# Patch tiles 2 to 4 of a vision tower's embedding in three rounded passes, with layer norm read from PSUM

## The chip, the cores and the metric

One core of a Trainium2 chip runs the whole program. The metric is the device time of one execution in microseconds, lower is better; several executions give a median.

## The reference, cut to what matters

Sixteen images of 3 x 96 x 96 become 37 rows each (36 patches of 16 x 16 x 3 = 768 values, and a class token), 592 tokens of 256 features. Attention over 16 heads and a mixture of eight experts follow.

```python
def reference(x, ...):
    patches = _patchify(x)                                   # (16, 36, 768)
    proj = jnp.einsum('bnk,dk->bnd', patches, W) + b         # 256 features
    h = jnp.concatenate([cls, proj], axis=1) + pos_embedding # (16, 37, 256)
    h = h + attention(layernorm(h), Wq, bq, Wk, bk, Wv, bv, Wo, bo)   # 16 heads of 64
    h = h + experts(layernorm(h), router_w, router_b, w1, b1, w2, b2) # 8 experts, top 2, capacity 93 here
    return h
```

## The kernel before

The 592 tokens are cut into five tiles of 128 (the last has 80), numbered 0 to 4 in the code. The 768 patch values are six chunks of 128 (`PC`). Every engine has its own hand-written program, and runs it strictly in order; engines meet through semaphores.

Start. SP and ScalarE's DMA queue send tile 0 and the embedding weights `wT` in six chunks each, in turn; SP then sends patch tiles 1 to 4, the constants behind tile 2, the weights of V, Q, K and the output, and small vectors (L277 to L297). TensorE runs five products of zeros as a warm-up (L985) and then `embed(t)` (L909): six plain f32 products per tile, each of which the profile shows as two records. `add_rows(t)` (L920) adds position, bias and class rows through a selection matrix, and signals `patch_mm`.

Layer norm of tile t. ScalarE copies the sum from its PSUM bank to `h_sb` (L461). VectorE takes moments (`moments`, L610) and ScalarE the standard deviation (`std_of`, L435); VectorE's `normalise` (L617) writes `ln_sb`. TensorE transposes it (`transpose_ln`, L926), ScalarE copies the transpose rounded to f32r (`lnT_hi`, L440) and VectorE subtracts for the rest (`lnT_low`, L630). Between these VectorE makes the masks and two constants in bf16 (L650 to L656).

Rounded products. V, Q and K are made in three passes each, high by high, high by low and low by high, out of f32r parts. ScalarE rounds the weights in twelve pieces of 512 columns (`weight_high`, L450; the first four are V's) and GpSimd subtracts for the low parts (L347). TensorE's `project_v(t)` (L944) makes both halves of 512 values of one tile, VectorE adds the bias into `v_rows` (L664), and SP moves these rows to the layout by images (L303), 20 moves. Then 17 of the 32 units of Q and K follow (`project_qk`, L961), and from L1153 on the attention steps. The experts' weights are loaded by SP as TensorE's counts free their places.

Of the kernel before, what the change touches and what calls it, by code (L numbers as in the profile page):

```python
# [10 lines left out]
D = 256  # L11
DC = D // 128
PATCH_IN = CHANNELS * PATCH * PATCH
PC = PATCH_IN // 128
# [9 lines left out]
NT = len(TILES)  # L24
# [5 lines left out]
BIG = 2.0 ** 126  # L30
WARM_UP = 5

# [10 lines left out]
def build(nc, patches, wT, emb, emb_sel, consts, wq, wk, wv, bqk, bv, wo, bo, rw, rb, w1, b1, w2, b2, sums, out):  # L43
# [3 lines left out]
    with ctx:  # L47
# [39 lines left out]
        patches_sb = sb("patches_sb", [128, NT, PC, 128], f32, r_patch)  # L87
        wT_sb = sb("wT_sb", [128, PC, D], f32, r_patch + 4 * NT * PC * 128)
        v_rows = sb("v_rows", [128, NT, 1024], f32, r_patch)
        v_sb = sb("v_sb", [W3, len(AT), 1024], f32, r_v)  # L90
# [90 lines left out]
        def sems(names):  # L181
# [3 lines left out]
            "const_in emb_in bv_in bqk_in wo_in bo_in router_in b1_in b2_in")  # L185
        wT_in = [sem(f"wT_in{c}") for c in range(PC)]
        patch0_in = [sem(f"patch0_in{c}") for c in range(PC)]
        emb_hi_ready, emb_ready, sel_ready, sqrt_table, exp_table = sems("emb_hi_ready emb_ready sel_ready sqrt_table exp_table")
# [5 lines left out]
        sums_in = [sem(f"sums_in{i}") for i in range(3)]  # L194
        v_grouped = sem("v_grouped")

# [81 lines left out]
        def _(sp):  # L278
            for c in range(PC):
                if c % 2:  # L280
                    sp.dma_start(patches_sb[:, 0, c, :], patches[:, 0, c, :]).then_inc(patch0_in[c], 16)
                else:
                    sp.dma_start(wT_sb[:, c, :], wT[:, c, :]).then_inc(wT_in[c], 16)
            for t in range(1, NT):
# [55 lines left out]
        def _(pool):  # L340
# [83 lines left out]
        def _(act):  # L424
            for c in range(PC):
                if c % 2:
                    act.dma_start(wT_sb[:, c, :], wT[:, c, :]).then_inc(wT_in[c], 16)
                else:
                    act.dma_start(patches_sb[:, 0, c, :], patches[:, 0, c, :]).then_inc(patch0_in[c], 16)
            act.dma_start(emb_sb[:, :], emb).then_inc(emb_in, 16)  # L430
# [25 lines left out]
            act.wait_ge(emb_in, 32)  # L456
            act.activation(sel_r[:, :], sel_sb[:, :], ACT.Copy).then_inc(sel_ready, 1)
            act.wait_ge(const_in, 16)
            for t, (s, n) in enumerate(TILES):
                act.wait_ge(patch_mm, t + 1)  # L460
                act.activation(h_sb[0:n, t, :], bank[EMBED_BANKS[t]][0:n, 0:D], ACT.Copy).then_inc(h_ready, 1)  # L461
                std_of(t)
                if t >= 2:
                    copy_lnT(t - 2)
                if t == 2:
                    for k in range(V_PIECES // 2):
                        weight_high(k)
                if t == 3:
                    for k in range(V_PIECES // 2, V_PIECES):
                        weight_high(k)  # L470
            copy_lnT(NT - 2)
            weight_high(V_PIECES)
            weight_high(V_PIECES + 1)
            copy_lnT(NT - 1)
            for k in range(V_PIECES + 2, len(W_PIECES)):
# [133 lines left out]
        def _(dve):  # L609
            def moments(i):  # L610
                t = i % NT
                n = TILES[t][1]
                dve.bn_stats(stats[0:n, i, :], h_sb[0:n, t, :]).then_inc(stats_ready, 1)
                dve.wait_ge(stats_ready, i + 1)
                dve.bn_aggr(mean_var[0:n, i, :], stats[0:n, i, :]).then_inc(mv_ready, 1)

            def normalise(i):  # L617
                t = i % NT
                n = TILES[t][1]
                dve.wait_ge(std_ready, i + 1)  # L620
# [6 lines left out]
                dve.tensor_scalar(ln_sb[0:n, i % 3, :], h_sb[0:n, t, :], mean_var[0:n, i, 0:1],  # L627
                                  rstd[0:n, i:i + 1], ALU.subtract, ALU.mult).then_inc(ln_ready, 1)
# [7 lines left out]

            dve.memset(zeros_bf[:, :], 0.0).then_inc(zeros_ready, 1)
            dve.wait_ge(emb_in, 32)
            dve.tensor_copy(emb_hi[:, :], emb_sb[:, :]).then_inc(emb_hi_ready, 1)
# [3 lines left out]
            for t in range(NT):  # L643
                dve.wait_ge(h_ready, t + 1)
                moments(t)
                if t >= 2:
                    lnT_low(t - 2)
                normalise(t)
                if t == 1:
                    dve.wait_ge(const_in, 16)  # L650
                    for j in range(4):
                        dve.tensor_copy(maskR[:, j, :], const_sb[:, C_MR:C_MR + W3]).then_inc(bf_ready, 1)
                    dve.tensor_copy(maskL[:, :], const_sb[:, C_ML:C_ML + W3]).then_inc(bf_ready, 1)
                    dve.tensor_copy(ones_bf[:, :], ones).then_inc(bf_ready, 1)
                    dve.tensor_copy(gate_parts[:, :, 2 * EXPERTS:PARTS], token_no).then_inc(token_no_ready, 1)
                    dve.tensor_copy(upto_bf[:, :], const_sb[:, C_TRI:C_TRI + 128]).then_inc(bf_ready, 1)  # L656
            lnT_low(NT - 2)

            dve.wait_ge(bv_in, 16)
            for u in range(2 * NT):  # L660
                t, half = u // 2, u % 2
                n = TILES[t][1]
# [243 lines left out]
        def _(pe):  # L906
            mm = pe.matmul

            def embed(t):  # L909
# [33 lines left out]

            def project_v(t):  # L944
                s, n = TILES[t]
                pe.wait_ge(lnT_lo_ready, t + 1)
                for half in range(2):
                    u = 2 * t + half
                    cols = slice(half * 512, (half + 1) * 512)
                    if t == 0:  # L950
                        pe.wait_ge(w_lo_ready, (half + 1) * V_PIECES // 2)
                    if u >= 3:
                        pe.wait_ge(v_ready, u - 2)
                    for c in range(DC):
                        parts = ((lnT_hi, w_hi[:, 2, c, cols]), (lnT_hi, wv_lo[:, c, cols]), (lnT_lo, w_hi[:, 2, c, cols]))
                        for k, (x, w) in enumerate(parts):
                            last = mm(bank[V_BANKS[u % 3]][0:n, :], x[:, c, s:s + n], w,  # L957
                                      start=c == 0 and k == 0, stop=c == DC - 1 and k == 2)
                    last.then_inc(v_mm, 1)

# [191 lines left out]
            for step in range(NG):  # L1152
                if step == 0:  # L1153
                    project_qk(late_unit(0, 0))
                    pe.wait_ge(bf_ready, 7)
                    pe.wait_ge(v_ready, 2 * NT)
# [188 lines left out]
```

## Time and profile before

| | us |
|---|---|
| median of 3 runs | 197.41 |
| lowest and highest | 197.29, 199.84 |
| the profiled execution | 197.26 |
| its span, first to last instruction | 195.0 |
| mean granted TensorE clock | 0.996 |

The profile is one execution. Busy times are by engine: PE is TensorE, PEld its weight loads, DVE is VectorE, ACT is ScalarE, POOL is GpSimd, SP is SyncE. Names that end in q are the queue side of an engine. "L918" is a line of the kernel. Row starts are microseconds from the start of the span. The ends of matmul rows are modelled, so consecutive rows can overlap; starts are the safer number.

### The profile page before, as it was taken

To read this page: it belongs to the slowest core of one execution; us is meant where nothing else is said; L and a number is where in the kernel's file an instruction comes from. 1 tells how busy PE (TensorE), PEld (TensorE's weight loads), DVE (VectorE), ACT (ScalarE), POOL (GpSimd) and SP (SyncE) were. 2 spreads that over 40 slices of the span, in tenths; PEclk is the share of its full clock that TensorE was granted. 3 is DMA by queue.
4 is the path that set the end of the run, shared out by engine and by line. 5 is a ranking of instruction groups with operands and counts; after the bars stand their busy time and mean duration, and the time that the engine had idled before them with its cause. 6 is when DMAs were issued, how large, how long until landed. Compare 5 with 4: busy or idle time off the path is not lost.

```text
span 195.0 us, 4262 instructions
## 1 busy us (share of the span) xinstructions
PE 183.6 (94%) x1586; PEld 164.5 (84%) x1586; DVE 114.7 (59%) x286; ACT 106.6 (55%) x369; POOL 79.4 (41%) x77
## 2 busy tenths in 40 slices
PE   7699999999998999888899999999999999999991
PEld 3387688799887888776789999999989999999991
DVE  0037874520164777777749768986466656555643
ACT  0234575066587445678886432833857657665700
POOL 1000889399013333163452032304032775397700
PEclk9999999999999999999999999999999999999998
DMA  5999916748400000292100029999007999521333
GB/s 142 326 409 409 362 50 193 172 112 281 152 2 3 0 3 0 44 387 72 74 18 5 0 73 358 309 385 296 3 0 233 244 385 348 150 24 20 44 104 124
DMA packets 19356, 30.81 MB, mean 158 GB/s; under 512 B 1758, under 2 KB 15029, under 8 KB 19243
## 3 DMA queue, kind: packets, MB, share of 16 engines
q1 hardware_dynamic: 17696, 29.22, 45.3%
q0 software_dynamic: 672, 0.59, 2.4%
q10 hardware_dynamic: 968, 0.72, 1.4%
q8 instruction: 13, 0.21, 0.5%
q14 instruction: 7, 0.06, 0.1%
HBM read 26.31 MB, written 1.80 MB: 144 GB/s over the span
## 4 chain that ended last, share of the span: by engine, by line
PE 75%; ACT 10%; DVE 8%; DMA 3%; issue 2%; SPq 1%; DVEq 0%; ACTq 0%
PE bank L1233 15%; PE bank L980 13%; PE bank L1249 12%; ACT e_sb L494 8%; PE bank L1078 8%; PE bank L957 7%; PE bank L1119 4%; PE bank L1059 3%; DMA patches_sb<-patches 3%; PE bank L1044 2%; DVE ln_sb L627 2%; DVE neg_max L681 2%; PE bank L918 1%; PE bank L1032 1%; PE bank L1101 1%
## 5 line engine op out<-in xcount | busy, mean ns | idle before, releaser
L494 ACT ACTIVATE e_sb<-bank,neg_max 111x111 f32<-111x111 f32 (+1 forms) x96 | 31.6, 352 | 17.2 <-DVE neg_max L681 16.3
L371 POOL TENSOR_TENSOR e_sb<-e_sb,row_inv 111x444 f32<-111x444 f32 (+1 forms) x24 | 20.0, 844 | 38.9 <-DVE row_inv L700 38.8
L1233 PE MATMUL bank<-xe_sb,w 128*128 128x93 f32 x256 | 29.8, 275 | 0.0
L1233 PEld LDWEIGHTS bank<-xe_sb,w 128*128 128x128 f32 x256 | 29.2, 192 | 0.0
L403 POOL TENSOR_TENSOR w_lo<-w,w_hi 128x1024 fp32r<-128x1024 f32 x8 | 21.6, 2704 | 12.2 <-ACT w_hi L547 6.5
L980 PE MATMUL bank<-lnT_hi,w_hi 128*128 128x296 f32 x64 | 20.7, 324 | 1.2 <-DVE qT_sb L714 0.9
L547 ACT ACTIVATE w_hi<-w 128x1024 fp32r<-128x1024 f32 x16 | 16.0, 1050 | 8.8 <-PE bank L1249 8.8
L494 ACT ACTIVATION_READ_ACCUMULATOR e_sb<-bank,neg_max 111x1 f32 (+1 forms) x96 | 20.7, 216 | 0.0
L586 ACT ACTIVATE bank<-bank,b_sb 128x93 f32<-128x93 f32 x64 | 15.8, 312 | 6.8 <-PE bank L1233 6.8
L980 PE MATMUL bank<-lnT_hi,wqk_lo 128*128 128x296 f32 x64 | 19.2, 300 | 0.0
L980 PE MATMUL bank<-lnT_lo,w_hi 128*128 128x296 f32 x64 | 19.0, 297 | 0.0
L1249 PE MATMUL bank<-w_hi,hidden_hi 128*93 128x256 f32 x64 | 18.4, 287 | 0.0
L1249 PE MATMUL bank<-w_lo,hidden_hi 128*93 128x256 f32 x64 | 18.0, 281 | 0.0
L1249 PE MATMUL bank<-w_hi,hidden_lo 128*93 128x256 f32 x64 | 18.0, 281 | 0.0
L918 PE MATMUL bank<-wT_sb,patches_sb 128*128 128x256 f32 (+1 forms) x60 | 15.5, 405 | 1.6 <-DMA wT_sb<-wT 0.9
L413 POOL DMA_INDIRECT sums<-y_sb,row_at x6 | 10.4, 1726 | 15.8 <-DMA sums<-y_sb,row_at 7.9
L918 PEld LDWEIGHTS bank<-wT_sb,patches_sb 128*128 128x128 f32 (+1 forms) x60 | 10.7, 190 | 6.0 <-DMA patches_sb<-patches 4.1
L980 PEld LDWEIGHTS bank<-lnT_hi,w_hi 128*128 128x128 f32 x64 | 12.0, 188 | 2.8 <-DVE qT_sb L714 1.2
L860 DVE CAST hidden_hi<-bank 128x372 fp32r<-128x372 f32 x16 | 8.7, 545 | 9.4 <-ACT bank L586 9.4
L691 DVE COPY eT_sb<-bank 111x444 f32<-111x444 f32 (+1 forms) x24 | 12.6, 559 | 1.2 <-PE bank L1044 1.2
L681 DVE TENSOR_REDUCE neg_max<-bank 111x4 f32<-111x444 f32 (+1 forms) x24 | 12.8, 556 | 0.7 <-PE bank L1032 0.5
L1059 PE MATMUL bank<-eT_sb,v_sb 111*64 111x111 f32 (+1 forms) x192 | 11.2, 257 | 2.0 <-DVE oT_lo L706 2.0
(148 smaller groups left out, 430.5 us busy)
## 6 DMA issues: line engine op xcount, KB each, us to landing
w<-w SPq DMA_DIRECT2D x16, 1024.0 KB, 7.7
patches_sb<-patches SPq DMA_DIRECT2D x4, 384.0 KB, 6.9
w_raw<-wv SPq DMA_DIRECT2D x1, 1024.0 KB, 9.4
w_raw<-wq SPq DMA_DIRECT2D x1, 1024.0 KB, 12.2
w_raw<-wk SPq DMA_DIRECT2D x1, 1024.0 KB, 14.2
wo_sb<-wo SPq DMA_DIRECT2D x1, 1024.0 KB, 16.6
b_sb<-b SPq DMA_DIRECT2D x1, 744.0 KB
bv_sb<-bv SPq DMA_DIRECT2D x1, 512.0 KB, 10.1
```

The source lines that it names most:

```text
L371: pool.tensor_tensor(e, e, row_inv[0:n, g % 2, b, :].unsqueeze(2).to_broadcast([n, 4, n]), ALU.mult).then_inc(norm_ready, 1)
L403: pool.tensor_tensor(w2_lo[e][:, cs, :], w2_sb[e][:, cs, :], w2_hi[e % 2][:, cs, :].bitcast(f32), ALU.subtract).then_inc(w2_lo1_ready, 1)
L494: act.activation(e_sb[0:n, g % 2, b, j, 0:n], score_bank(g, b)[0:n, j * W3:j * W3 + n], ACT.Exp, bias=neg_max[0:n, g % 2, b, j:j + 1], acc ...
L547: act.activation(w2_hi[e % 2][:, cs, :], w2_sb[e][:, cs, :], ACT.Copy).then_inc(w2_hi_ready, 1)
L586: act.activation(bank[HIDDEN_BANKS[q]][:, k * CAP:(k + 1) * CAP], bank[UP_BANKS[q]][:, k * CAP:(k + 1) * CAP], ACT.Gelu, bias=b1_sb[:, e, ...
L681: dve.tensor_reduce(neg_max[0:n, g % 2, b, :], score_bank(g, b)[0:n, 0:4 * W3].rearrange("p (j n) -> p j n", j=4)[:, :, 0:n], AX.X, ALU.ma ...
L918: mm(dst, patches_sb[:, t, c, 0:n], wT_sb[:, c, :], start=c == 0, stop=False)
L980: last = mm(dst, w, x[:, c, tokens], start=c == 0 and k == 0, stop=c == DC - 1 and k == 2)
L1059: last = mm(bank[OUT_BANK][64 * b:64 * b + 64, j * W3:j * W3 + n], v_sb[0:n, a, head * HD:(head + 1) * HD], eT_sb[0:n, g % 2, b, j, 0:n], ...
L1078: last = mm(bank[WO_BANKS[t]][0:n, 0:D], x, w[:, c, :], start=c == 0 and k == 0, stop=c == PAIRS - 1 and k == 2)
L1233: last = mm(bank[UP_BANKS[q]][:, k * CAP:(k + 1) * CAP], w1_sb[e][:, c, hc * 128:(hc + 1) * 128], xe_sb[:, c, e, :], start=c == 0, stop=c ...
L1249: last = mm(bank[DOWN_BANKS[e % 2]][0:CAP, 0:D], x, w[:, c, :], start=c == 0 and k == 0, stop=c == HC - 1 and k == 2)
```

## The change

Patch tiles 2, 3 and 4 (`SPLIT = 2`) are multiplied in three rounded passes. ScalarE rounds the patches to f32r, GpSimd subtracts for the low part, VectorE makes both parts of the weights. Tiles 0 and 1 stay plain f32. Tile 0 and the weights arrive in two halves each, tile 0 on SP's queue, the weights on ScalarE's. Moments and normalisation of the first layer norm read the PSUM bank; the copy to `h_sb` comes later and waits for `ln_ready`. V is made in units (tile, half) in the order (0,0), (1,0), (0,1), (1,1), then by tile. The masks go from VectorE to ScalarE, the warm-up has eight products instead of five.

```diff
-WARM_UP = 5
+WARM_UP = 8
+SPLIT = 2
+        split_hi = sb("split_hi", [128, NT - SPLIT, PC, 128], f32r, r_qk)
+        split_lo, wT_hi, wT_lo = ...   # behind it, in the region of qT_sb and kT_sb
+        V_ORDER = [(0, 0), (1, 0), (0, 1), (1, 1)] + [(t, half) for t in range(2, NT) for half in range(2)]
@@ sync
-            for c in range(PC):
-                ... (chunks of patches_sb and wT_sb in turn)
+            for i in range(2):
+                cs = slice(i * PC // 2, (i + 1) * PC // 2)
+                sp.dma_start(patches_sb[:, 0, cs, :], patches[:, 0, cs, :]).then_inc(patch0_in[i], 16)
             for t, a, first_row, end_row in V_MOVES:
-                sp.wait_ge(v_ready, 2 * (t + 1))
+                sp.wait_ge(v_ready, V_ORDER.index((t, 1)) + 1)
@@ gpsimd, ahead of the pieces of the weights
+            for t in range(SPLIT, NT):
+                pool.wait_ge(split_hi_ready, t - SPLIT + 1)
+                pool.tensor_tensor(split_lo[:, t - SPLIT, :, :], patches_sb[:, t, :, :],
+                                   split_hi[:, t - SPLIT, :, :].bitcast(f32), ALU.subtract).then_inc(split_lo_ready, 1)
             for t, (s, n) in enumerate(TILES):
-                pool.wait_ge(ln_ready, t + 1)
+                pool.wait_ge(h_ready, t + 1)
@@ scalar
+            for i in range(2):
+                cs = slice(i * PC // 2, (i + 1) * PC // 2)
+                act.dma_start(wT_sb[:, cs, :], wT[:, cs, :]).then_inc(wT_in[i], 16)
-            for t, (s, n) in enumerate(TILES):
-                act.wait_ge(patch_mm, t + 1)
-                act.activation(h_sb[0:n, t, :], bank[EMBED_BANKS[t]][0:n, 0:D], ACT.Copy).then_inc(h_ready, 1)
-                std_of(t)
-                if t >= 2:
-                    copy_lnT(t - 2)
-                if t == 2:
-                    for k in range(V_PIECES // 2):
-                        weight_high(k)
-                ...
+            def copy_h(t):
+                act.wait_ge(ln_ready, t + 1)
+                act.activation(h_sb[0:n, t, :], bank[EMBED_BANKS[t]][0:n, 0:D], ACT.Copy).then_inc(h_ready, 1)
+            def high_patches(t):
+                act.wait_ge(patches_in[t], 16)
+                act.activation(split_hi[:, t - SPLIT, :, :], patches_sb[:, t, :, :], ACT.Copy).then_inc(split_hi_ready, 1)
+            high_patches(2)
+            high_patches(3)
             act.wait_ge(const_in, 16)
+            std_of(0)
+            high_patches(4)
+            std_of(1)
+            copy_h(0)
+            copy_h(1)
+            std_of(2)
+            copy_lnT(0)
+            for k in range(V_PIECES):
+                weight_high(k)
+            copy_h(2)
+            std_of(3)
+            copy_lnT(1)
             weight_high(V_PIECES)
+            std_of(4)
+            copy_lnT(2)
+            copy_lnT(3)
             weight_high(V_PIECES + 1)
+            copy_h(3)
+            copy_h(4)
+            copy_lnT(4)
+            ... (maskR in one operation, maskL, ones_bf, upto_bf, gate_parts, by ACT.Copy)
@@ vector
-                dve.bn_stats(stats[0:n, i, :], h_sb[0:n, t, :]).then_inc(stats_ready, 1)
+                src = bank[EMBED_BANKS[t]][0:n, 0:D] if i < NT else h_sb[0:n, t, :]
+                dve.bn_stats(stats[0:n, i, :], src).then_inc(stats_ready, 1)
     (normalise reads the same src)
+            for i in range(2):
+                cs = slice(i * PC // 2, (i + 1) * PC // 2)
+                dve.wait_ge(wT_in[i], 16)
+                dve.tensor_copy(wT_hi[:, cs, :], wT_sb[:, cs, :]).then_inc(wT_hi_ready, 1)
+                dve.wait_ge(wT_hi_ready, i + 1)
+                dve.tensor_tensor(wT_lo[:, cs, :], wT_sb[:, cs, :], wT_hi[:, cs, :].bitcast(f32), ALU.subtract)
             for t in range(NT):
-                dve.wait_ge(h_ready, t + 1)
+                dve.wait_ge(patch_mm, t + 1)
-                if t == 1:
-                    ... (masks and constants)
@@ tensor, embed(t)
                 for c in range(PC):
-                    if t == 0:
-                        pe.wait_ge(patch0_in[c], 16)
-                        pe.wait_ge(wT_in[c], 16)
-                    mm(dst, patches_sb[:, t, c, 0:n], wT_sb[:, c, :], start=c == 0, stop=False)
+                    ... (the same, in halves, and only for t < SPLIT)
+                if t >= SPLIT:
+                    pe.wait_ge(split_hi_ready, t - SPLIT + 1)
+                    pe.wait_ge(wT_lo_ready, 2)
+                    for c in range(PC):
+                        mm(dst, hi[:, c, :], wT_hi[:, c, :], start=c == 0, stop=False)
+                        mm(dst, hi[:, c, :], wT_lo[:, c, :], start=False, stop=False)
+                    pe.wait_ge(split_lo_ready, t - SPLIT + 1)
+                    for c in range(PC):
+                        mm(dst, lo[:, c, :], wT_hi[:, c, :], start=False, stop=False)
@@ tensor, behind the embedding
             project_v(0)
+            project_v(1)
             transpose_ln(NT - 1)
-            for t in range(1, NT):
-                project_v(t)
+            for u in range(2, len(V_ORDER)):
+                project_v(u)      # one unit (tile, half) of V_ORDER
```

## Rows read from the trace of the kernel before

**Rows 1.** The page: an engine's busy time, and the chain's shares by engine.
```profile
PE 183.6 (94%) x1586; PEld 164.5 (84%) x1586; DVE 114.7 (59%) x286; ACT 106.6 (55%) x369; POOL 79.4 (41%) x77
PE 75%; ACT 10%; DVE 8%; DMA 3%; issue 2%; SPq 1%; DVEq 0%; ACTq 0%
```
**Rows 2.** The chain in order of time: start us, us, what.
```profile
16.32 0.51 DVE maskR L652 x4
...
27.03 11.12 PE bank L957 x48
38.15 14.82 PE bank L980 x108
...
61.39 0.59 PE bank L1059 x16
```
**Rows 3.** Timeline, TensorE until V: start us, us, engine, line, tiles, count, idle before.
```profile
3.43 2.05 PE L918 MATMUL bank<-wT_sb,patches_sb 128*128 128x256 f32 x4
6.33 2.26 PE L918 MATMUL bank<-wT_sb,patches_sb 128*128 128x256 f32 x8 [0.85 <-DMA wT_sb<-wT]
...
7.46 0.73 PEld L918 LDWEIGHTS bank<-wT_sb,patches_sb 128*128 128x128 f32 x4 [0.39 <-DMA patches_sb<-patches]
9.38 2.86 PE L918 MATMUL bank<-wT_sb,patches_sb 128*128 128x256 f32 x12 [0.78 <-DMA patches_sb<-patches]
12.83 2.86 PE L918 MATMUL bank<-wT_sb,patches_sb 128*128 128x256 f32 x12
16.32 2.75 PE L918 MATMUL bank<-wT_sb,patches_sb 128*128 128x256 f32 x12
19.71 2.75 PE L918 MATMUL bank<-wT_sb,patches_sb 128*80 128x256 f32 x12
22.79 0.44 PE L939 MATMUL bank<-const_sb,ln_sb 128*128 128x128 f32 x2
23.87 0.48 PE L957 MATMUL bank<-w_hi,lnT_hi 128*128 128x512 f32 x1
```
**Rows 4.** Timeline, the layer norm of tile 0, and GpSimd beside that of tile 3.
```profile
12.77 0.38 ACT L461 ACTIVATE h_sb<-bank 128x256 f32<-128x256 f32 x1 [2.15 <-PE bank L924]
...
13.86 0.29 ACT L438 ACTIVATE std<-mean_var,const_sb 128x1 f32<-128x1 f32 x1 [0.71 <-DVE mean_var L615]
...
14.39 0.41 DVE L627 TENSOR_SCALAR ln_sb<-h_sb,mean_var,rstd 128x256 f32<-128x256 f32 x1
22.18 1.45 DVE L627 TENSOR_SCALAR ln_sb<-h_sb,mean_var,rstd 128x256 f32<-128x256 f32 x1
22.21 2.56 POOL L353 TENSOR_TENSOR wv_lo<-w_raw,w_hi 128x512 fp32r<-128x512 f32 x2 [0.62 <-ACT w_hi L454]
25.63 10.09 POOL L353 TENSOR_TENSOR wqk_lo<-w_raw,w_hi 128x512 fp32r<-128x512 f32 x8 [0.86 <-ACT w_hi L454]
```
**Rows 5.** Stretches: busy time of five engines, granted clock, DMA share, GB/s.
```profile
2.00:6.00 4.00, 3.48 (x8) 1.47 (x6) 0.00 (x0) 1.39 (x2) 0.00 (x0) 1.00 0.89 236
6.00:8.00 2.00, 1.66 (x7) 1.00 (x7) 0.00 (x0) 0.10 (x1) 0.00 (x0) 1.00 1.08 381
8.00:10.00 2.00, 1.22 (x6) 0.77 (x6) 0.08 (x1) 0.08 (x1) 0.00 (x0) 1.00 1.02 329
10.00:14.00 4.00, 4.00 (x20) 3.21 (x19) 1.23 (x4) 1.14 (x3) 0.00 (x0) 1.00 1.04 410
```
**Rows 6.** The chain again, at the output projection, and a weight load from the page.
```profile
98.08 3.08 PE bank L1078 x24
...
109.99 2.84 PE bank L1078 x24
...
L980 PEld LDWEIGHTS bank<-lnT_hi,w_hi 128*128 128x128 f32 x64 | 12.0, 188 | 2.8 <-DVE qT_sb L714 1.2
```
**Rows 7.** The page and the timeline: GpSimd on 1024 columns, ScalarE on 512.
```profile
L403 POOL TENSOR_TENSOR w_lo<-w,w_hi 128x1024 fp32r<-128x1024 f32 x8 | 21.6, 2704 | 12.2 <-ACT w_hi L547 6.5
...
27.79 2.70 ACT L454 ACTIVATE w_hi<-w_raw 128x512 fp32r<-128x512 f32 x5
```

More of the change, by code:

```diff
@@ L88, in build @@
         wT_sb = sb("wT_sb", [128, PC, D], f32, r_patch + 4 * NT * PC * 128)
+        split_hi = sb("split_hi", [128, NT - SPLIT, PC, 128], f32r, r_qk)
+        split_lo = sb("split_lo", [128, NT - SPLIT, PC, 128], f32r, r_qk + 4 * (NT - SPLIT) * PC * 128)
+        wT_hi = sb("wT_hi", [128, PC, D], f32r, r_qk + 8 * (NT - SPLIT) * PC * 128)
+        wT_lo = sb("wT_lo", [128, PC, D], f32r, r_qk + 8 * (NT - SPLIT) * PC * 128 + 4 * PC * D)
         v_rows = sb("v_rows", [128, NT, 1024], f32, r_patch)
@@ L185, in build @@
             "const_in emb_in bv_in bqk_in wo_in bo_in router_in b1_in b2_in")
-        wT_in = [sem(f"wT_in{c}") for c in range(PC)]
-        patch0_in = [sem(f"patch0_in{c}") for c in range(PC)]
+        wT_in = [sem(f"wT_in{i}") for i in range(2)]
+        patch0_in = [sem(f"patch0_in{i}") for i in range(2)]
         emb_hi_ready, emb_ready, sel_ready, sqrt_table, exp_table = sems("emb_hi_ready emb_ready sel_ready sqrt_table exp_table")
@@ L424, in _ @@
         def _(act):
[L425 to L429, printed above, removed]
+            for i in range(2):
+                cs = slice(i * PC // 2, (i + 1) * PC // 2)
+                act.dma_start(wT_sb[:, cs, :], wT[:, cs, :]).then_inc(wT_in[i], 16)
             act.dma_start(emb_sb[:, :], emb).then_inc(emb_in, 16)
@@ new lines, in _ @@
+            copy_h(4)
+            copy_lnT(4)
+            act.activation(maskR[:, :, :], const_sb[:, C_MR:C_MR + W3].unsqueeze(1).to_broadcast([128, 4, W3]),
+                           ACT.Copy).then_inc(bf_ready, 1)
+            act.activation(maskL[:, :], const_sb[:, C_ML:C_ML + W3], ACT.Copy).then_inc(bf_ready, 1)
+            act.activation(ones_bf[:, :], ones, ACT.Copy).then_inc(bf_ready, 1)
+            act.activation(upto_bf[:, :], const_sb[:, C_TRI:C_TRI + 128], ACT.Copy).then_inc(bf_ready, 1)
@@ L475, in _ @@
+            act.activation(gate_parts[:, :, 2 * EXPERTS:PARTS], token_no, ACT.Copy).then_inc(token_no_ready, 1)
             for k in range(V_PIECES + 2, len(W_PIECES)):
@@ L637, in _ @@
             dve.memset(zeros_bf[:, :], 0.0).then_inc(zeros_ready, 1)
+            for i in range(2):
[3 more added lines that the diff above has]
+                dve.wait_ge(wT_hi_ready, i + 1)
+                dve.tensor_tensor(wT_lo[:, cs, :], wT_sb[:, cs, :], wT_hi[:, cs, :].bitcast(f32), ALU.subtract)\
+                   .then_inc(wT_lo_ready, 1)
             dve.wait_ge(emb_in, 32)
@@ L648, in _ @@
                 normalise(t)
-                if t == 1:
[L650 to L656, printed above, removed]
             lnT_low(NT - 2)
             dve.wait_ge(bv_in, 16)
-            for u in range(2 * NT):
-                t, half = u // 2, u % 2
+            for u, (t, half) in enumerate(V_ORDER):
                 n = TILES[t][1]
@@ L914, in embed @@
                 for c in range(PC):
-                    if t == 0:
-                        pe.wait_ge(patch0_in[c], 16)
-                        pe.wait_ge(wT_in[c], 16)
-                    mm(dst, patches_sb[:, t, c, 0:n], wT_sb[:, c, :], start=c == 0, stop=False)
+                    if t == 0 and c % (PC // 2) == 0:
+                        pe.wait_ge(patch0_in[c // (PC // 2)], 16)
+                        pe.wait_ge(wT_in[c // (PC // 2)], 16)
+                    if t < SPLIT:
+                        mm(dst, patches_sb[:, t, c, 0:n], wT_sb[:, c, :], start=c == 0, stop=False)
+                if t >= SPLIT:
+                    pe.wait_ge(split_hi_ready, t - SPLIT + 1)
+                    pe.wait_ge(wT_lo_ready, 2)
+                    hi, lo = split_hi[:, t - SPLIT, :, 0:n], split_lo[:, t - SPLIT, :, 0:n]
+                    for c in range(PC):
[4 more added lines that the diff above has]
+                        mm(dst, lo[:, c, :], wT_hi[:, c, :], start=False, stop=False)
             def add_rows(t):
@@ L941, in transpose_ln, with project_v @@
                 last.then_inc(ln_T, 1)
-            def project_v(t):
+            def project_v(u):
+                t, half = V_ORDER[u]
                 s, n = TILES[t]
                 pe.wait_ge(lnT_lo_ready, t + 1)
[L947 to L959, printed above, removed]
+                cols = slice(half * 512, (half + 1) * 512)
+                if t < 2:
+                    pe.wait_ge(w_lo_ready, (half + 1) * V_PIECES // 2)
+                if u >= 3:
+                    pe.wait_ge(v_ready, u - 2)
+                for c in range(DC):
+                    parts = ((lnT_hi, w_hi[:, 2, c, cols]), (lnT_hi, wv_lo[:, c, cols]), (lnT_lo, w_hi[:, 2, c, cols]))
+                    for k, (x, w) in enumerate(parts):
+                        last = mm(bank[V_BANKS[u % 3]][0:n, :], x[:, c, s:s + n], w,
+                                  start=c == 0 and k == 0, stop=c == DC - 1 and k == 2)
+                last.then_inc(v_mm, 1)
             def project_qk(u):
@@ L1154, in _ @@
                     project_qk(late_unit(0, 0))
-                    pe.wait_ge(bf_ready, 7)
+                    pe.wait_ge(bf_ready, 4)
                     pe.wait_ge(v_ready, 2 * NT)
```

16 lines of the change are left out of this document (5 added, 11 removed).

## The prediction

> **What bounds the kernel now.** I read the page first: TensorE is busy 94% of the span and carries 75% of the chain that ended last, while the transfers hold 3% of that chain [rows 1]. So a change to the front of the kernel pays only by as much as it moves the moment from which TensorE never rests again. The chain in order of time shows that moment [rows 2]: once the V products run (L957), 48 of them fill 11.12 us and 108 passes of Q and K (L980) 14.82, back to back until 53.0. Everything behind is released by TensorE's own progress (the expert loads of SP wait for its counts), so I expect it to move rigidly. Two moments matter, both in the timeline [rows 3]: S, the start of tile 1's products, which wait for their transfer until 9.38, and V, the first V product, 23.87, thus S + 14.49.
>
> The timeline splits the 14.49: tile 1 and the rows of tiles 0 and 1 take 3.45 (9.38 to 12.83); tile 2 3.49 (to 16.32); tile 3 3.39 (to 19.71); tile 4 3.33 (to the end of the transposes of 22.79, 23.04, of 0.44 less the overlap); a stall of 0.64 for the normalised rows; 0.19 for the transposes up to V [rows 3]. One tile is 12 passes in 2.86 us, 0.238 each: every f32 product of 256 columns is two records.
>
> The stall has a source of its own. The subtract-multiply of layer norm lasts 0.41 us at 14.39 and 1.45 at 22.18, just where a GpSimd subtraction starts (22.21) [rows 4]; it happens for tiles 2 and 3. The Trainium skill, SBUF — State Buffer, "SBUF: two separate sides", says that a VectorE operation in a mode with two SBUF ports and a GpSimd operation exclude each other for a whole instruction. By that rule the trace agrees (1.45 against 0.41), and the PSUM source of the changed kernel would be free of it; the sum below takes only the undisturbed row.
>
> **The change, part by part.**
>
> Transfers: 12 pieces of 64 and 128 KB for tile 0 and the weights become four halves, and tile 1 is issued behind two transfers of its queue rather than six. What must land first is 0.79 + 0.39 = 1.18 MB. The core moved a mean of 236 GB/s in 2 to 6 us, 381 in 6 to 8, 329 in 8 to 10 and 410 from then on [rows 5]: 1.18 MB by 6.6, used at 7.46 (0.86 later) [rows 3]; 1.70 MB, with tile 1 and the small row tables, by 7.95, used at 9.38 (1.4 later). With a third of the transfers, each row of them longer, the early pace lies between 236 and 410. At 410 from 2.0 on, 1.18 MB are there at 4.9 and usable at 5.8; at 236 at 7.0 and 7.9. I take 330, nearer to the later rate since the small pieces are gone: 5.6, usable at 6.4. Tile 0's second half is then 6 x 0.238 = 1.43 more: 7.85. Tile 1 (1.64 MB) comes at 7.5 at the full rate, at 8.15 at 330. S = 7.9, bounds 7.4 and 9.4 (nothing won): 1.5 us earlier. The first half is wanted only when the eight warm-up products end: five, from about 1.2, were over at 3.43 [rows 3], so eight at about 4.8; it hides.
>
> TensorE: tiles 2 to 4 go from 12 passes to 18 single-record ones. The nearest row is the output projection, also three rounded parts of 256 columns with 128 rows: 24 in 2.84 to 3.08 [rows 6], 0.118 to 0.128 each; at 0.124 the 18 take 2.23 instead of 2.86, so 0.63 less, 1.9 for three tiles (bounds 1.5 and 2.2). Without the stall, TensorE alone would reach V at S + 3.45 + 3.49 + 3.39 + 3.33 - 1.9 + 0.2 = S + 12.0.
>
> ScalarE's roundings of tiles 2 to 4: 512 columns are 0.54 apart (2.70 for five) [rows 7], so 768 about 0.83. By the same account of bytes (2.10, 2.87 and 3.26 MB, and 1.4 us) tiles 2, 3 and 4 land now at 10.5, 12.6 and 13.5; with the earlier bytes I expect 9.2, 11.1 and 12.1. Tile 2 is rounded at 10.0 and is wanted at S + 3.45 = 11.4. Tile 3 stands ahead of the first standard deviation in ScalarE's order: done 11.95, where the deviation wants 11.9. Tile 4: done 13.0, before the second. They just fit. GpSimd's three subtractions: 1.26 for 512 (10.09 for eight) [rows 4] and 2.70 for 1024 [rows 7], so 2.0 for 768: done 12.1, 14.1 and 16.1; the low passes want them at 12.8, 15.6 and 18.3 (twelve passes, 1.5, are ahead of them). The first has 0.7 us of cover; without it TensorE waits the difference. VectorE rounds and subtracts the weights in two halves of 768 columns: even at the pace of its 256-column operation (0.41 [rows 4], so at most 1.2 each) the last two end at 6.4 + 2.4 and what is left of the first half, some 10, ahead of 11.4; it hides.
>
> Layer norm from PSUM takes the copy (0.38 [rows 4]) out of the line of each tile; a PSUM read of VectorE in this place is not in the trace of before; bounds are nothing and 0.1 per operation (512 columns are the nearest, but of two inputs), and I take 0.04 each, two per tile. The mask casts (0.51 us of VectorE for four at 16.32 [rows 2], and four small ones behind) go to ScalarE behind the embedding, as about 1.3 us, covered by the V products.
>
> The line through ScalarE and VectorE decides. The counts of tile 0 come at S + 3.4 (12.77 in the row of the copy). One tile needs, from the end of the copy at 13.15 to the end of the subtract-multiply at 14.80, 1.65 [rows 4] (deviation from 13.86, subtract-multiply from 14.39), 1.7 with the PSUM surcharge: tile 0 done S + 5.1, tile 1 S + 6.75, moments of tile 2 S + 7.5. Then ScalarE in order: deviation 2 and a transpose copy to S + 8.0, four weight pieces 4 x 0.55 to S + 10.2, copy of tile 2 to 10.5, deviation 3 and the next copy to S + 11.0. VectorE: lower part 0.4, reciprocal 0.17, subtract-multiply 0.45, to S + 12.1; transposes, V at S + 12.3. That is 0.3 behind TensorE's own S + 12.0, so the four weight pieces are the next to be late. Against S + 14.49 it is 2.2 us. V's weights must land by S + 8.0 = 15.9: by the account of bytes (4.31 MB) they land now at 14.7 + 1.4 = 16.1, and with the bytes earlier at about 14.8: covered.
>
> Behind V: first low weight pieces at 16.5 + 2 x 1.26 = 19.0, wanted at 20.2; the fourth at 21.6, wanted at 23.0 by the halves-first order. GpSimd's eight Q and K pieces end near 33.4, the first four by 28.2, before Q and K begin at 34.5. Nothing is late there by these rows. SP's moves of V tile 0 wait for the third unit instead of the second, 1.4 us; the first use of moved V is at 61.4 [rows 2], which hides it. GpSimd's addition to the residual now waits for the copy, which ends 20 us before its place in GpSimd's order.
>
> **Sum:** 1.5 + 2.2 = 3.7 us. The profiled execution took 197.26 for a span of 195.0; the median is 197.41. 197.4 - 3.7 = 193.7.
>
> **The rivals.**
>
> The fast end: full transfer rate (S = 7.4) and a ScalarE line that is no later than TensorE (S + 12.0): V at 19.4, 4.5 us, 192.9. For it speaks that four large transfers replace twelve; against it the slack of nothing in the ScalarE line. Anything beyond 3.95 us is over 2%: chance 0.38 with what lies between.
>
> The transfers do not come earlier: the 236 GB/s of 2 to 6 us aren't due to small pieces, or the weights' halves share the engines with tiles 1 and 2. S = 9.4, V = 21.7, 195.2. Chance 0.17. The same if patch tiles 3 and 4 keep their present landing (12.6 and 13.5) while S falls: deviation 1 waits for the rounding of tile 4, 14.3 rather than 13.7, V 0.6 later, 194.3; it lies within the forecast.
>
> The gain is lost behind V: the three new GpSimd subtractions (6 us) push its Q and K pieces so late that TensorE waits there. They would have to cost 2.7 each, as for 1024 columns, and weight pieces 6 to 11 to be held up by ScalarE's masks as well; up to all is lost, 197.4. Now its last piece is done at 35.7 (25.63 + 10.09) [rows 4] and wanted by the last early unit, 16 units of 6 x 0.137 (14.82 for 108) = 0.82 us behind 38.15, at 51.3 [rows 2]. Chance 0.04.
>
> Slower: TensorE's clock. The passes between 3.43 and 5.48 take 0.51 us, those from 9.38 on 0.238 [rows 3], the lower and the higher level, though the granted clock reads 1.00 throughout [rows 5]. If the wait of a microsecond or more between the two halves keeps the engine at the lower level (1.2 GHz) for half of tile 0 and tile 1, that is 18 x 0.27 = 4.9 us more than forecast, 198.6. It decides once more than 14 passes run slow. Against it: the engine sat idle from 5.48 to 6.33 already and came back fast, and eight warm-up products now cover to 4.8. Chance 0.03. Passes bound by the loading of 128 columns (188 ns each) would take 18 x 0.188 = 3.4 a tile, 3.5 us more than forecast for three, 197.2; but the output projection loads as much and takes 0.124 a pass [rows 6], 0.01.
>
> **How the numbers follow.** The forecast and what lies about it within 2%, 0.37; fast end 0.38; late transfers 0.17; lost behind V 0.04; clock or loading 0.04. Faster by over 2% (below 193.5, about what a measurement of this kernel can tell from no change) 0.38, within 2% 0.58, slower 0.04. The range runs from 192.8 (fast end) to 195.8, past the case of late transfers.
>
> **What would show it.** Right: tile 1's products start near 7.9, V at S + 12.3, VectorE's subtract-multiply 0.45 throughout, the 18 passes 2.2 us, V to Q and K unbroken. Wrong: a gap ahead of the low passes of tile 2 (GpSimd), the first deviation waiting for ScalarE's rounding of tile 3, TensorE waiting at L957 for low weight pieces, or S still above 9.

## The result, and the profile after

| | before | after |
|---|---|---|
| median, us | 197.78 | 195.90 |
| lowest to highest | 197.29 to 199.84 | 195.73 to 196.00 |
| profiled execution | 197.26 | 196.00 |
| its span | 195.0 | 194.2 |
| start of tile 1's products (S) | 9.38 | 10.55 |
| start of tile 0's rows | 12.16 | 13.24 |
| first V product (V) | 23.87 | 22.90 |

"Rows" are the products of `add_rows`, which close a tile. The median before is now of four executions, against three in the part ahead of the prediction. The ratio of after to before is 0.9921, 95% interval 0.9894 to 0.9947; this ratio and those below compare fast executions, so they are not exactly the quotient of two medians. The kernel is faster by 0.8%, less than 2%. The forecast was 193.7 with a range to 195.8, and 195.9 lies just outside; of the 3.7 us, by the ratio 1.6 came.

The page of the changed kernel, its engines and its chain, in place of [rows 1]:

```profile
PE 184.2 (95%) x1607; PEld 167.1 (86%) x1607; DVE 116.4 (60%) x282; ACT 110.1 (57%) x377; POOL 84.4 (43%) x80
PE 82%; ACT 9%; DVE 3%; DMA 2%; issue 1%; DVEq 0%; ACTq 0%
```

VectorE has gone from 8% of the chain to 3%, transfers from 3% to 2%, and TensorE from 75% to 82%: the layer norm is off the path, and the front of the kernel is now TensorE's own work. The chain in order of time, with the rows that stand for [rows 2]:

```profile
0.74 4.63 DMA patches_sb<-patches
...
5.42 7.89 PE bank L949 x24
...
22.55 0.59 PE bank L980 x4
23.14 2.78 PE bank L997 x12
25.93 0.14 PE bank L980 x2
26.07 11.12 PE bank L997 x48
37.18 14.82 PE bank L1020 x108
```

These 48 products of V take 11.12 us and those of Q and K 14.82, as before; they start 0.96 and 0.97 us earlier (27.03 and 38.15 in [rows 2]). The first product of the experts is at 132.97 against 133.83, 0.86 earlier, so nearly all that is won at V is kept. The whole difference has to be looked for ahead of V. The row that matters is the second: 24 passes in 7.89 us. At the pace of [rows 3], 0.238 each, they take 5.7.

The timeline of TensorE, in place of [rows 3]:

```profile
1.19 3.60 PE L1027 MATMUL bank<-zeros_bf 128*128 128x512 bf16 x8 [1.19 <-DVE zeros_bf L669]
5.42 7.89 PE L949 MATMUL bank<-wT_sb,patches_sb 128*128 128x256 f32 x24 [0.63 <-DMA patches_sb<-patches]
...
10.55 2.75 PE L949 MATMUL bank<-wT_sb,patches_sb 128*128 128x256 f32 x12
13.24 0.38 PE L964 MATMUL bank<-emb_hi,sel_r 39*128 39x256 f32 x1
...
22.48 0.66 PE L980 MATMUL bank<-const_sb,ln_sb 128*128 128x128 f32 x4
22.90 0.47 PE L997 MATMUL bank<-w_hi,lnT_hi 128*128 128x512 f32 x1
```

The row at 10.55 is the second half of the 24 passes, tile 1's, seen in a window of its own; S is 10.55 in the changed kernel, and V is S + 12.35.

From the rows of tile 0 to V it is 9.66 us (13.24 to 22.90); before it was 11.71 (12.16 to 23.87). That part won 2.05 us. But the rows of tile 0 begin 1.08 us later than before. Tile 0's products could start only at 5.42, where its first chunk let them start at 3.43 before, but from 5.42 on TensorE waits for no transfer at all. The passes themselves say what took the time. Their records from 7 to 9 us and from 11 us on (least, median and greatest duration in ns, first and last start):

```profile
L949 PE MATMUL bank<-wT_sb,patches_sb x7: 634/634/634, 6.4 to 9.0; 128*128 128x256 f32 x7
L949 PE MATMUL bank<-wT_sb,patches_sb x11: 379/379/379, 10.8 to 12.9; 128*128 128x256 f32 x11
```

TensorE ran at the lower of its two clock levels (1.2 GHz) until some 10 us, and at 2.4 GHz behind that. In the kernel before, the passes were short from 6.33 on [rows 3]. The loss is 7.8 - 5.7 = 2.1 us. The granted clock in the profile's rows doesn't show it: it reads 1.00 for these stretches in both kernels. The trace also keeps a list of changes of the granted clock. Its first entry, to the full value, stands at 10.40 us in the changed kernel and at 5.89 in the kernel before, where the long passes end (in the changed kernel within the pass from 10.27, of 447 ns; before, in a pause); below it is called the rise.

### The profile page after: what moved, and what is told of

Its sections match the earlier page's. It is cut to its first block, busy times and chain, and to the rows that moved or that the text cites. A ratio compares the mean times of both kernels' runs of the same rounds, so it can differ in the third digit from the quotient of the medians.

```text
span 194.2 us, 4308 instructions
## 1 busy us (share of the span) xinstructions
PE 184.2 (95%) x1607; PEld 167.1 (86%) x1607; DVE 116.4 (60%) x282; ACT 110.1 (57%) x377; POOL 84.4 (43%) x80
## 4 chain that ended last, share of the span: by engine, by line
PE 82%; ACT 9%; DVE 3%; DMA 2%; issue 1%; DVEq 0%; ACTq 0%
PE bank L1274 15%; PE bank L1020 13%; PE bank L1290 12%; ACT e_sb L524 8%; PE bank L1119 8%; PE bank L997 7%; PE bank L949 4%; PE bank L1160 4%; PE bank L1100 3%; DMA patches_sb<-patches 2%; PE bank L1085 2%; DVE neg_max L711 2%; PE bank L980 1%; PE bank L1073 1%; PE bank L1142 1%; PE bank L1303 1%
## 5 line engine op out<-in xcount | busy, mean ns | idle before, releaser
L744 DVE TENSOR_SCALAR qT_sb<-bank,bqk_sb 128x296 f32<-128x296 f32 x7 | 3.6, 517 | 15.7 <-PE bank L1020 15.7
L898 DVE TENSOR_TENSOR w_lo<-w,w_hi 128x1024 fp32r<-128x1024 f32 x8 | 10.7, 1341 | 3.4 <-ACT w_hi L577 3.3
```

## The experiments

The first seven are about the start. The last five undo one part each in the changed kernel with ten warm-up products, after_w10, which the first of them had shown to be free of the late clock.

### The number of warm-up products

```diff
-WARM_UP = 8
+WARM_UP = 5      # after_w5; 10 in after_w10, 12 in after_w12, 9 in after_w9
```

> The changed kernel with five warm-up products instead of eight; nothing else. In the changed kernel 24 plain passes of tiles 0 and 1 took 7.8 us (5.42 to 13.24) where at the higher level of TensorE's clock they take 5.7. Theory A (the idle stretch between the warm-up and tile 0 delays the rise of the clock): the idle stretch grows from 0.6 to about 2 us, the rise comes no earlier, and the kernel is as slow as the changed one or up to 1 us slower (195.9 to 197). Theory B (the rise comes at a moment that these products do not set): the time is that of the changed kernel within 0.4 us. Theory C (transfers alone are late, the clock plays no part): 195.9, and the passes keep their durations.

> The changed kernel with ten warm-up products, which end at about 5.4 us where tile 0's first half lands. Theory A: no idle stretch, the clock rises near 6 us as in the kernel before, rows of tile 0 start near 11.2 instead of 13.24, the first V product near 20.9, the time about 194. Theory B and C: 195.9 within 0.4.

> The changed kernel with twelve warm-up products, to about 6.0 to 6.3 us, past the landing of tile 0's first half. Theory A: the clock rises near 6 us; tile 0 starts up to 0.9 us later than it could, but both halves are there by then; 194 to 194.6. Theory B and C: 195.9 or up to 0.9 more.

> The changed kernel with nine warm-up products, to about 5.2 us, so that 0.2 us of pause remain. Theory A: in most executions as with ten, 194.0 to 194.5, or, if 0.2 us of pause suffice to delay the rise, 195.9. Theory D: between, with both kinds of execution.

| products | median, us | ratio to before, 95% interval | spans of the executions | pause ahead of tile 0 | rise | first V product |
|---|---|---|---|---|---|---|
| 5 | 195.49 | 0.989 (0.9837 to 0.9944) | 193.0 to 193.8 | 1.79 | 9.80 | 22.55 |
| 8, the changed kernel | 195.90 | 0.9921 (0.9894 to 0.9947) | 193.9 to 194.2 | 0.63 | 10.40 | 22.90 |
| 9 | 194.20 | 0.9848 (0.9781 to 0.9914) | 192.3 to 192.7 | 0.47 | 4.61 | 21.09 |
| 10 | 194.09 | 0.9831 (0.9781 to 0.9881) | 192.2 to 192.3 | none | 5.72 | 20.96 |
| 12 | 194.15 | 0.9835 (0.9785 to 0.9886) | 192.1 to 192.5 | none | 4.81 | 20.99 |

Pause, rise and V are of the one execution that was traced. The distance from tile 0's rows to V is 9.66 to 9.68 us in all five, so what differs lies ahead of tile 0's rows.

after_w10, timeline of TensorE:

```profile
1.19 4.45 PE L1027 MATMUL bank<-zeros_bf 128*128 128x512 bf16 x10 [1.19 <-DVE zeros_bf L669]
5.43 2.92 PE L949 MATMUL bank<-wT_sb,patches_sb 128*128 128x256 f32 x12
8.51 2.86 PE L949 MATMUL bank<-wT_sb,patches_sb 128*128 128x256 f32 x12 [0.16 <-DMA patches_sb<-patches]
11.30 0.38 PE L964 MATMUL bank<-emb_hi,sel_r 39*128 39x256 f32 x1
```

By its ratio after_w10 is 1.7% faster than the kernel before (1.2% to 2.2% by the interval). Two products that compute nothing, in a stretch in which TensorE had nothing else to do, are worth 1.8 us against the changed kernel (195.90, measured apart, beside a kernel before with the same median). Tile 0 starts at the same moment (5.43 and 5.42) and takes 2.92 us; the rows of tile 0 come at 11.30 instead of 13.24, and V 1.94 us earlier. Theory C falls, since the transfers are the same. Theory B falls too, as the four executions with eight products and the four with ten don't overlap. But theory A wasn't right on after_w5 either: it said as slow as the changed kernel or slower, and the time was 0.4 us less. The pause was nearly three times as long there (1.79 us), and the rise came at 9.80, not later. A longer pause didn't cost more.

```profile
5.29 7.65 PE L949 MATMUL bank<-wT_sb,patches_sb 128*128 128x256 f32 x24 [1.79 <-DMA patches_sb<-patches]
```

For after_w9 theory A allowed two outcomes, and the trace shows how the shorter one came about. Its pause was not 0.2 us but 0.47, nearly that of the changed kernel, and none of its four executions was late:

```profile
1.19 3.79 PE L1027 MATMUL bank<-zeros_bf 128*128 128x512 bf16 x9 [1.19 <-DVE zeros_bf L669]
5.45 6.04 PE L949 MATMUL bank<-wT_sb,patches_sb 128*128 128x256 f32 x24 [0.47 <-DMA patches_sb<-patches]
```

Eight products take 3.60 us in the changed kernel, 0.45 each, so nine at that level are 4.05. They took 3.79: the last ones were already at the higher level. So the clock rose within the warm-up here (4.61), and the pause behind it did no harm. The moment of the rise isn't fixed. Ten products took 4.45 us in the trace of after_w10, all at the lower level, and 3.93 in another (of w10_v_by_tile, below), where the rise is within them, at 4.46.

### Ten products, two of them behind the pause

```diff
             last.then_inc(warm_mm, 1)          # after eight products
+            pe.wait_ge(patch0_in[0], 16)
+            pe.wait_ge(wT_in[0], 16)
+            (two more of the same product)
```

> Ten warm-up products as in after_w10, but TensorE waits for tile 0's first half and the first half of the weights after the eighth, so that two products follow an idle stretch of about 0.6 us (4.8 to 5.4). Theory A (the idle stretch delays the rise of the clock): the rise comes near 10 us as in the changed kernel, tile 0 starts at 6.3, the rows of tile 0 near 14, the first V product near 23.5, 196.5 to 197. Theory B (the number of products in all sets it): the rise is near 6 us, the first V product near 21.8, 195.0.

The median is 194.06 (0.9841, 0.9788 to 0.9893), but the five executions fall in two groups: one at 195.65 with a span of 193.8, and four at 193.89 to 194.43 with spans of 192.1 to 192.6. The longer one is the one that was profiled:

```profile
5.48 1.03 PE L1031 MATMUL bank<-zeros_bf 128*128 128x512 bf16 x2 [0.70 <-DMA patches_sb<-patches]
```

Behind that pause of 0.70 us the passes from 6.7 to 8.9 lasted 634 ns in the median, the rise came at 8.99, and V at 22.57; theory A had said near 10 and near 23.5. So the pause can do what it does in the changed kernel, but here it did so in one execution of five, where theory A as I wrote it asked for all. Neither theory gives that mixture. The four shorter executions were not traced. Their rise may have come within the eight products, as it came before 4.79 in three other traces (4.61 in after_w9, 4.46 in w10_v_by_tile, 4.19 in w10_chunks), or behind the pause; no run here shows which, and so none shows what the two products behind the pause did.

### The pause filled by an f32 product

```diff
+            last = mm(bank[7][:, 0:256], zeros_bf[:, 0:256].bitcast(f32), zeros_bf[:, :].bitcast(f32), start=True, stop=True)
             last.then_inc(warm_mm, 1)          # after eight bf16 products
```

> The changed kernel, with one plain f32 product of 256 columns (two records, about 0.95 us at the lower level) behind the eight bf16 ones, so that TensorE is busy without a pause until about 5.7 us. Theory A (an idle stretch before tile 0 delays the rise of the clock): rise by 7 us, the first V product near 21.2, about 194.3. Theory D (only the bf16 products help it; f32 passes count for little, so ten of them are needed whatever the pause): rise near 10 us, the first V product near 23.2, 196.0 to 196.4.

194.24 us (0.9849, 0.9782 to 0.9917), spans 192.2 to 192.9, V at 21.09. Theory D falls: with eight bf16 products and one f32 product behind them the clock is up in time in four executions of four. In the trace it rises at 4.84, within the f32 product, which so takes 0.73 us where 0.95 was expected for the lower level.

```profile
1.18 3.59 PE L1027 MATMUL bank<-zeros_bf 128*128 128x512 bf16 x8 [1.18 <-DVE zeros_bf L669]
4.57 0.73 PE L1028 MATMUL bank<-zeros_bf 128*128 128x256 f32 x2
5.43 6.07 PE L949 MATMUL bank<-wT_sb,patches_sb 128*128 128x256 f32 x24
```

### Eight products in the kernel before

```diff
-WARM_UP = 5
+WARM_UP = 8
```

> The kernel before with eight warm-up products, to about 4.8 us; its first chunks land at 3.4, so tile 0's first four passes start 1.4 us later, under the wait for the later chunks. All theories: 197.4 to 198 and the first V product near 23.9, since tile 1's transfer at 9.38 decides. If the clock rises later than 5.9 us here, the eight products are themselves what delays it.

197.20 us (0.9983, 0.9957 to 1.001): no difference.

```profile
4.58 3.75 PE L918 MATMUL bank<-wT_sb,patches_sb 128*128 128x256 f32 x12
10.19 2.86 PE L918 MATMUL bank<-wT_sb,patches_sb 128*128 128x256 f32 x12 [1.86 <-DMA patches_sb<-patches]
```

Tile 0's chunks are there when the eight products end, so there is no pause at that point. The rise is at 6.60, later than the 5.9 that the expectation named as a sign against the eight products. It is no such sign: where no pause came first, the rise moved between 4.19 and 6.73 over the traces (last section). Nor does it cost anything, since tile 1 waits for its transfer until 10.19 in this trace. The profile of before has 9.38 there; that moment varies between executions, as the times of before do (196.32 to 200.06 over 13 of them).

### Each part of the change undone

```diff
# w10_plain: tiles 2 to 4 in plain f32
-                    if t < SPLIT:
+                    if True:
-                if t >= SPLIT:
+                if False:
     (and no high_patches, split_lo, wT_hi, wT_lo)
```

> after_w10 with tiles 2 to 4 in plain f32 again; ScalarE's, GpSimd's and VectorE's rounding and subtracting of patches and embedding weights are left out. By the prediction's term for TensorE (1.9 us for three tiles) the first V product comes at S + 14.3 and the time is 196.0; by the distances between the rows of successive tiles in the changed kernel's trace (2.96 mean against 3.41 before) it is 1.4 us: S + 13.85, 195.5. If the three passes win nothing because another line decides: 194.1.

195.43 us (0.9914, 0.9889 to 0.9938), V at 22.43 against 20.96: 1.47 us for the three tiles, near the second of the expectations. 0.09 of it is a later start of tile 0's rows (11.39 against 11.30), with a rise at 6.73; from these rows to V it is 1.38 (11.04 against 9.66).

```diff
# w10_chunks: six transfers each for tile 0 and the weights, on both queues in turn
-            for i in range(2):
-                cs = slice(i * PC // 2, (i + 1) * PC // 2)
-                sp.dma_start(patches_sb[:, 0, cs, :], patches[:, 0, cs, :]).then_inc(patch0_in[i], 16)
+            for c in range(PC):
+                ... (as in the kernel before; waits by chunk)
```

> after_w10 with tile 0 and the weights in six chunks each on both queues, as before. If the halves bring tile 1 earlier (8.51 in after_w10 against 9.38 before): tile 1's products start at 9.2 to 9.5, the first V product near 21.8, 195.0. If the number of transfers plays no part: S stays at 8.5 and the time at 194.1.

195.62 us (0.9927, 0.9897 to 0.9957). Tile 1 starts at 9.74 against 8.51, V at 22.19, so 1.23 us for the form of the transfers, which is their number, their size and which queue takes what; no run separates these. From tile 0's rows to V it is 9.66 us as in after_w10. Stretches of w10_chunks, then of after_w10 (last column GB/s):

```profile
2.00:6.00 4.00, 3.85 (x13) 1.74 (x11) 0.00 (x0) 1.39 (x2) 0.00 (x0) 1.00 0.83 233
6.00:8.00 2.00, 1.57 (x5) 0.88 (x6) 1.52 (x2) 0.10 (x1) 0.00 (x0) 1.00 1.08 375
```

```profile
2.00:6.00 4.00, 4.00 (x11) 1.78 (x10) 0.94 (x2) 1.49 (x2) 0.00 (x0) 1.00 0.94 329
6.00:8.00 2.00, 2.00 (x11) 1.63 (x9) 1.97 (x3) 0.00 (x0) 0.00 (x0) 1.00 1.05 333
```

From 2 to 6 us the core moves 233 GB/s with chunks and 329 with halves. From 6 to 8 the halves are a little slower, 333 against 375.

```diff
# w10_ln_copy: layer norm from the copy, ScalarE's copy ahead of each deviation
-                src = bank[EMBED_BANKS[t]][0:n, 0:D] if i < NT else h_sb[0:n, t, :]
+                src = h_sb[0:n, t, :]
```

> after_w10 with the first layer norm from the copy in SBUF, and ScalarE's copy ahead of each tile's deviation. By the prediction's line: 0.4 us per tile more in the line through tile 2, and VectorE's subtract-multiply 0.41 alone but about 1.45 where a GpSimd subtraction runs beside it, so 1 to 2.5 us: 195.1 to 196.6. If the two engines do not hold each other up, it stays 0.41 throughout and the time is at most 194.8.

195.25 us (0.9915, 0.9885 to 0.9945), V at 22.26, behind a wait of 1.12 us for `ln_sb` ahead of the last two transposes. VectorE and GpSimd in w10_ln_copy:

```profile
13.70 0.57 DVE L659 TENSOR_SCALAR ln_sb<-h_sb,mean_var,rstd 128x256 f32<-128x256 f32 x1
14.28 1.83 POOL L355 TENSOR_TENSOR split_lo<-patches_sb,split_hi 128x768 fp32r<-128x768 f32 x1 [0.16 <-ACT split_hi L474]
15.70 0.55 DVE L659 TENSOR_SCALAR ln_sb<-h_sb,mean_var,rstd 128x256 f32<-128x256 f32 x1
...
17.97 1.49 DVE L659 TENSOR_SCALAR ln_sb<-h_sb,mean_var,rstd 128x256 f32<-128x256 f32 x1
18.00 5.14 POOL L364 TENSOR_TENSOR wv_lo<-w_raw,w_hi 128x512 fp32r<-128x512 f32 x4 [1.90 <-ACT w_hi L463]
```

The same operation in after_w10, of which the source lies in PSUM:

```profile
17.03 0.54 DVE L659 TENSOR_SCALAR ln_sb<-bank,mean_var,rstd 128x256 f32<-128x256 f32 x1
```

GpSimd's first weight piece begins at 17.07 there, 0.04 us behind it, as close as in the other trace (0.03), and VectorE doesn't wait. That is the row pair of [rows 4] (1.45 beside GpSimd, 0.41 alone) with one side changed. The operations of 0.57 and 0.55 are not undisturbed either. A GpSimd subtraction runs beside each, and each ends 0.15 us behind the end of that subtraction (the one that ends at 16.11, VectorE's at 16.26); the long one ends 0.15 us behind the weight piece that began at 18.00. Two more in this trace last 0.41 and 0.84 and end 0.15 to 0.18 behind a GpSimd subtraction. So how long VectorE is held depends on how much of GpSimd's instruction is left. From PSUM all five last 0.54 to 0.55 in after_w10. The rule of the Trainium skill that the prediction named (SBUF — State Buffer, "SBUF: two separate sides"), by which one engine waits out the other's whole instruction, agrees with these ends. The undoing puts two things back at once, this hold and the copy in the line of each tile, and their shares of the 1.30 us at V were not separated.

### The order of V, and the masks

```diff
-        V_ORDER = [(0, 0), (1, 0), (0, 1), (1, 1)] + [(t, half) for t in range(2, NT) for half in range(2)]
+        V_ORDER = [(t, half) for t in range(NT) for half in range(2)]
```

> after_w10 with V's units by tile again. The fourth low weight piece is done near 22.4 in the trace of after_w10 or earlier and would be wanted at 22.4, one unit sooner than with the halves first. By the prediction the new order only covers this: 194.1, or up to 0.5 more if the piece is late.

194.28 us (0.9849, 0.9783 to 0.9915), V at 21.05, no gap behind it. The halves-first order covers a wait that doesn't come, with 0.26 us to spare: GpSimd's four pieces of V last from 17.16 to 22.18 in that trace, and the unit that wants the fourth begins at 21.05 + 1.39 = 22.44.

> after_w10 with the masks and constants cast by VectorE behind the layer norm of tile 1, as before. They take 1.0 us there. The prediction's line through ScalarE and VectorE puts tile 2's moments on the path: 0.3 to 1.0 us later, 194.4 to 195.1. If TensorE alone sets V in after_w10 by now and the line has room: 194.1.

```diff
# w10_masks: in VectorE's loop over tiles, behind normalise(1)
+                if t == 1:
+                    (four casts of maskR, one each of maskL, ones_bf, gate_parts, upto_bf)
```

195.18 us (0.9896, 0.9829 to 0.9964), V at 22.25: 1.29 us, more than the casts were expected to cost.

```profile
15.30 1.16 DVE L685 CAST maskR<-const_sb 128x111 bf16<-128x111 f32 x4
...
16.85 0.41 DVE L638 BATCH_NORM_STATS2 stats<-bank 128x6 f32<-128x256 f32 x1
```

Four casts take 1.16 us in this place, where the chain had 0.51 for them before [rows 2]. The first alone takes 0.79, the others 0.20 each; it ends at 16.09, just behind GpSimd's last subtraction of patches (14.18 to 16.02), which fits the same hold as above. All eight hold up tile 2's moments until 16.85; in after_w10 these begin at 15.23.

## Why the prediction missed, point by point

**S, and the clock: here it failed.** The step reads "five, from about 1.2, were over at 3.43, so eight at about 4.8; it hides". The end of the warm-up was right (1.19 + 3.60 = 4.79). What I hadn't worked out was when the first half lands: I gave times for the second half and tile 1 only. My own pace would even have put it in time: 0.59 MB at 330 GB/s from 2.0, and 0.86 until it can be used, is 4.65. But 330 is a mean over 2 to 6 us, and the first microsecond of it is slow, so that by 4.0 only 0.47 of the 0.59 MB had moved (changed kernel, last column GB/s):

```profile
2.00:3.00 1.00, 1.00 (x4) 0.43 (x3) 0.00 (x0) 0.33 (x1) 0.00 (x0) 1.00 0.57 141
3.00:4.00 1.00, 1.00 (x4) 0.32 (x3) 0.00 (x0) 0.99 (x2) 0.00 (x0) 1.00 0.93 330
```

It landed at 5.37, so TensorE paused for 0.63 us ahead of the rise of its clock, which then came at 10.40. S became 10.55 instead of 7.9, past the 9 that the prediction had named as a sign of being wrong. The clock stood in the rivals, but for a wait between the two halves, with 0.03, and the point held against it was that a pause from 5.48 to 6.33 had done nothing. In that trace the rise is at 5.89, inside the pause, which thus began only 0.41 us ahead of it and says little of a pause that comes earlier. The price of a slow pass was off too, 0.27 more than a fast one: the twelve passes of tile 0 take 5.13 us here (5.42 to 10.55) and 2.79 in after_w10 (8.51 to 11.30), 0.2 more each. Measured, the late rise costs 1.94 us at V and 1.8 in the medians (195.90 against 194.09, measured apart). It is most of what is missing to the forecast: without it, after_w10 has 194.09 where 193.7 stood, inside the range. V is S + 12.35 in the changed kernel and S + 12.45 in after_w10, where S + 12.3 was forecast, so what made the time miss lies ahead of S.

**The transfers.** The pace of 330 GB/s from 2 to 6 us was right (329 in after_w10), but I let it be followed by 400, and from 6 to 8 it stayed at 333. S is 8.51 with the clock in order, not 7.9, within the bounds of 7.4 and 9.4. Of the 1.5 us that were to come, 0.9 came by that trace; the single undoing gives 1.23.

**TensorE's passes.** Mis-sized: 1.9 us forecast with a lower bound of 1.5, and 1.38 to 1.47 measured. From tile 0's rows to tile 4's a tile takes 2.95 us in the mean against 3.41 before, 0.46 less, where 0.63 was forecast. A pass itself is 0.119 as assumed, but the first of each tile is not. The chain of the changed kernel at tile 2:

```profile
13.97 0.31 PE bank L955
14.28 0.12 PE bank L956
...
15.59 0.72 PE bank L959 x6
```

Twelve passes take 1.62 with the first at 0.31, and six 0.72: 2.34 rather than 2.23, and a plain tile is 2.78 from its first pass to its rows (12.83 to 15.61) rather than 2.86.

**The line through ScalarE and VectorE.** It was given as S + 12.3 and the decider, 0.3 behind TensorE. Measured from S = 8.51, V is S + 12.45, and TensorE sets it: the four transposes ahead of V run without a wait. Tile 3's normalised rows, the last that TensorE needs ahead of V, are done at 20.39 (19.84 + 0.55), and the transposes begin at 20.55. The line and TensorE's work are thus within some tenths of each other, as forecast, with the order the other way round; TensorE's passes win less than was forecast. Its parts: the subtract-multiply from PSUM is 0.54, not 0.45; the roundings are 0.83 each, as forecast; GpSimd's subtractions 1.8 (5.43 for three) where 2.0 stood, without a wait of TensorE for them. From tile 0's rows to V the change wins 2.05 of the 2.2 forecast even in the trace with the late clock. The undoings of the passes, the layer norm and the masks cost 1.38, 1.34 and 1.23 us from tile 0's rows to V, 3.95 in sum, where the whole wins 2.05 there. That fits this closeness: whichever line is lengthened becomes the last. The undoing of the transfers (1.23) comes ahead of tile 0's rows and is not part of it.

**Behind V.** As forecast: nothing waits there. The order by halves was costed at nothing as a cover, and no gain of it can be seen (194.28 without it, 194.09 with it, and no gap in either).

**What stays open.** Why four executions of five were short with two bf16 products behind a pause, while none of four was with the f32 passes of tile 0 behind a similar one (and none of four with five products, the shortest of which had a span of 193.0). Only the long one of the five was traced. A pause ahead of the rise doesn't delay it by itself, as the kernel before shows, where one began at 5.48 and the rise came at 5.89. Which part of the time ahead of the rise has to be free of pauses is not shown. That the pause at 4.79 is what made the rise late in the changed kernel rests on filling it: nine, ten or twelve products, or eight and an f32 one, gave spans of 192.1 to 192.9 in sixteen executions of sixteen, where the changed kernel has 193.9 to 194.2.

## What to carry to other kernels

Work out the landing of the first tile that TensorE needs, and let the warm-up reach past it: a warm-up that ended 0.63 us too early cost 1.8 us here, and one that was two products longer than needed cost nothing measurable (twelve gave 194.15, ten 194.09). For the first landing use the pace of the first microseconds, not a mean over four of them. When a change shortens several lines that end at nearly the same moment, weigh each by undoing it in the finished kernel, and don't add the weights. Layer norm's subtract-multiply beside GpSimd was better read from PSUM than from a copy in SBUF: 0.54 us each time, where the copy gave 0.41 undisturbed and up to 1.49.

## What was not expected of the hardware

The rise of TensorE's clock moves between executions: ten bf16 products took 4.45, 3.93 and 3.80 us in three traces (after_w10, w10_v_by_tile, w10_chunks), though nothing in the products differs. These are the moments by the traces' lists of clock changes, beside the first pause of TensorE behind its first product at 1.19:

| kernel | first pause, us | rise, us |
|---|---|---|
| w10_chunks | 5.85 to 6.13 | 4.19 |
| w10_v_by_tile | 5.12 to 5.35 | 4.46 |
| after_w9 | 4.98 to 5.45 | 4.61 |
| after_w12, fill_f32 | none ahead of the rise | 4.81, 4.84 |
| w10_ln_copy | none ahead of the rise | 5.06 |
| after_w10 | none ahead of the rise | 5.72 |
| before | 5.48 to 6.33 | 5.89 |
| w10_masks, before_w8, w10_plain | none ahead of the rise | 6.19, 6.60, 6.73 |
| gap_8_2 (the longer execution) | 4.78 to 5.48 | 8.99 |
| after_w5 | 3.50 to 5.29 | 9.80 |
| after | 4.79 to 5.42 | 10.40 |

With a pause of 0.63 us ahead of it, the rise came at 10.40, though TensorE was busy without a break from 5.42 on. The profile's granted clock read 1.00 through all of it, so the pass durations (634 against 379 ns for 256 columns) are the place to look at in the first microseconds.
